# A chunk's LayerNorm centring and its copies, exchanged with the value projection and the value copy, in a macaron transformer kernel

## The chip, the cores and the metric

The kernel runs on one core of one Trainium2 chip. The metric is the device time of one execution in microseconds. The version before takes 900.51 us, the median of 3 runs (898.62 to 901.74).

## The reference

The input is x of 2 sequences x 1024 tokens x 128 features. The program computes a feed-forward-and-attention network twice, with a state-space mixer between:

```
x = x + 0.5 * FFN(layernorm(x))      # "pass one", m = 0 in the kernel
x = x +       MIX(layernorm(x))      # FFT convolution mixer, computed with Toeplitz blocks
x = x + 0.5 * FFN(layernorm(x))      # "pass two", m = 1, the same weights
```

FFN has two layers. Each layer, all in float32:

```
h = shift_token(x); q, k, v = split(h @ wqkv)     # 8 heads of 64
q = l2norm(q) * qs;  k = l2norm(k) * ksc;  rotary with xpos scales
o = local_attention(q, k, v)                      # windows of 64, each looks at itself and the one before
x = x + o @ wo
h = shift_token(x);  h = (h - mean) / sqrt(var + 1e-5) * lg + lb
a, g = split(h @ w1 + b1);  x = x + (a * gelu(g)) @ w2 + b2
```

## The kernel before, in words

Features lie on partitions for everything that is normed or fed forward; tokens lie on partitions for queries, keys and values. A token tile is 128 tokens, a chunk is 512. Each pass runs 32 token tiles (2 layers x 16) through a software pipeline of STEPS = 34 steps, `for k in range(STEPS)`, written out by hand once for each engine (`macaron_pe`, `macaron_act`, `macaron_dve`, `macaron_pool`, `macaron_sync`). Every engine works through its own list in the written order; semaphores tie them together. In step k TensorE runs, in this order: the transposes of tile k-2's queries and keys (`transposes`, L498 and L505), the query and key projections of tile k (`queries_keys`, L475 and L478), in some steps the centring of a chunk (`center_chunk`, which calls `norm_center`, L348), in some the spread of its inverse deviation (L379), the value projection of tile k-1 (`values`, L486), masks and scores of tile k-2 (`scores`, L520 and L531), the transposes of tile k-3's probabilities (L546 and L555), the chunk's variance sums (`norm_var`, L360), the output projection (L592) and the context (`context`, L575). Steps with k % 4 = 1 end with the upward feed-forward matmuls (`ups`, L418), steps with k % 4 = 2 hold the downward ones (L424).

ScalarE in the same step: `query_copy` (L751) and `key_copy` (L757) out of PSUM, then in a centring step `norm_square` (L354, the squares; L355, the copy of the centred chunk), then `value_copy` (L781), the squares of queries and keys (two L765), two copies of transposed probabilities (L772), the exponentials (`exponent`, L800), the context copy (L789), and gelus (L431).

A step is a centring step where `norm_at(m, k)` gives a norm: k = 0, 2, 4 (the outer norm of chunks 1 to 3, from `x_main`) and k = 8, 12, ..., 32 (the inner norm of a chunk of the feed-forward, from `hsh`), so 10 in each pass. The inner one reads `hsh`, the token-shifted chunk, which SyncE makes with two DMAs (`shifted_norm`, L1088) once VectorE has added the fourth residual of the chunk (L925) in step k-1. The centring therefore waits on `s_hsh`. It also waits for its PSUM bank OB to be free (`s_eo`, the context copy of tile k-4), for the norm before it (`s_yn`) and for the chunk that used xa before (`s_fin`). The value projection waits on `s_eq`, the query copy of tile k-2 (of the same step), since both use bank TQ.

Who waits for the results: `norm_var` and VectorE's scaling wait for L355; the DMAs that mix the windows' values (`mix_values`, L1095 and L1096) and the second probability transposes (L555) wait for the value copy; VectorE's `squares_sum` (L912) waits for the L765 squares; `norm_vare` (L368) follows it on VectorE, and `context` (L575) waits for that in a centring step; VectorE's `row_max` (L890) waits for the scores and the exponentials wait for it.

The last chunk of a pass and the four norms of the mixer are centred outside the lines that the change touches.

Of the kernel before, what the change touches and what calls it, by code (L numbers as in the profile page):

```python
# [79 lines left out]
def build(nc, ins, kpad, rotd, out):  # L80
    with ExitStack() as ctx:
# [257 lines left out]
        def live(i):  # L339
            return 0 <= i < RUN  # L340
# [111 lines left out]
        def macaron_pe(pe, m):  # L452
# [203 lines left out]
            for k in range(STEPS):  # L656
                if m == 0 and k == 2:
                    pe.wait_ge(s_mask, 1)
                if live(k - 2):
                    transposes(k - 2)  # L660
                if live(k):
                    queries_keys(k)
                if norm_at(m, k) is not None:
                    center_chunk(k)
                if norm_at(m, k - 1) is not None:
                    spread_chunk(k - 1)
                if live(k - 1):
                    values(k - 1)
                if live(k - 2):
                    scores(k - 2, k)  # L670
                if live(k - 3):
                    prob_transposes(k - 3)
                if downs_at(k) is not None:
                    downs(downs_at(k))
                if norm_at(m, k) is not None:
                    norm_var(pe, norm_at(m, k)[0], OB)
                if m == 0 and k == 3:
                    bias_up()
                if m == 0 and k == 33:
                    norm_var(pe, MIX_N[0], QB)  # L680
                    norm_var(pe, MIX_N[1], KB)
                if live(k - 4):
                    out_project(k - 4, k)
                if live(k - 3):
                    context(k - 3, k)
                if m == 0 and k == 32:
                    pe.wait_ge(s_sqq, RUN)
                    pe.wait_ge(s_sqk, RUN)
                    pe.wait_ge(s_mac, 2)
                    norm_center(pe, MIX_N[0], QB, main(0))  # L690
                    norm_center(pe, MIX_N[1], KB, main(1))
                if m == 0 and k == 33:
                    norm_spread(pe, MIX_N[0], QB)
                    norm_spread(pe, MIX_N[1], KB)
                if ups_at(k) is not None:
                    ups(ups_at(k), k)
# [46 lines left out]
        def macaron_act(act, m):  # L743
            t0, n0, c0 = RUN * m, NORMS * m, LCHUNKS * m

            def query_copy(i):
                t = t0 + i
                act.wait_ge(s_tq, t + 1)
                if t:
                    act.wait_ge(s_sc, t)  # L750
                act.activation(qT, TQ[:, :].rearrange("p (j c) -> p j c", j=4), ACT.Copy).then_inc(s_eq, 1)  # L751

            def key_copy(i):
                t = t0 + i
                act.wait_ge(s_tk, t + 1)
                a, c = K_SLOT[(t % 2, 0)], K_SLOT[(t % 2, 1)]
                act.activation(kT[:, :, a:c + 1:c - a, :], TK[:, :].rearrange("p (j h c) -> p j h c", j=4, h=2),  # L757
                               ACT.Copy).then_inc(s_ek, 1)

            def square(i, bk, at, s_from, s_to):  # L760
                t = t0 + i
                act.wait_ge(s_from, t + 1)
                if t > 1:
                    act.wait_ge(s_ss, t - 1)
                act.activation(sq[t % 2][:, at:at + INNER], bk[:, :], ACT.Square).then_inc(s_to, 1)  # L765

            def prob_copy(i, r, bk, s_from, s_to):
                t = t0 + i
                act.wait_ge(s_from, t + 1)
                if t and r == 0:  # L770
                    act.wait_ge(s_pv, t)
                act.activation(pT[:, r, :, :], bk[:, :].rearrange("p (j c) -> p j c", j=4), ACT.Copy).then_inc(s_to, 1)  # L772

            def value_copy(i):
                t = t0 + i
                act.wait_ge(s_v, t + 1)
                if t > 2:
                    act.wait_ge(s_pv, t - 2)
                if t > 1:
                    act.wait_ge(s_vm[(t - 2) % 3], 32 * ((t - 2) // 3 + 1))  # L780
                act.activation(v[t % 3][:, :, :], TQ[:, :].rearrange("p (h c) -> p h c", h=H),  # L781
                               ACT.Copy).then_inc(s_ev, 1)

            def context_copy(i):
                t = t0 + i
                act.wait_ge(s_pv, t + 1)
                if t:
                    act.wait_ge(s_wo, t)
                act.activation(oT, OB[:, :].rearrange("p (j c) -> p j c", j=4), ACT.Copy).then_inc(s_eo, 1)  # L789

            def exponent(i):
                t = t0 + i
                act.wait_ge(s_mx, t + 1)
                if t:
                    act.wait_ge(s_p1, t)
                if t > 1:
                    act.wait_ge(s_rs, t - 1)
                for r in range(2):
                    for j in range(4):
                        last = act.activation(prob[:, r, j, :], SC[r][:, j * P:(j + 1) * P], ACT.Exp,  # L800
                                              bias=mx[:, 4 * r + j:4 * r + j + 1],
                                              accum_out=esum[:, t % 2, 4 * r + j:4 * r + j + 1])
                last.then_inc(s_exp, 1)

            def gelus(c):
                if m == 0 and c == 0:
                    act.wait_ge(s_bc, 1)
                for u in range(FB):
                    gelu_block(act, c0 + c, u)
                if m == 0 and c == 0:  # L810
                    wf = w_t.rearrange("p c g t -> p c (g t)")
                    act.wait_ge(s_pw, POWER_STEPS)
                    for i in range(2):
                        act.activation(wf[:, i, :], wf[:, i, :], ACT.Sin).then_inc(s_trig, 1)

            if m == 0:
                norm_square(act, n0, OB, norm_dst(0))
            for k in range(STEPS):
                if m == 0 and k == 2:
                    act.wait_ge(s_kz, 16)  # L820
                if m == 0 and k == 1:
                    act.wait_ge(s_mp, 32)
                    act.activation(sm[:, 0, :], prm[:, 0, :], ACT.Exp).then_inc(s_dt, 1)
                if live(k - 2):
                    query_copy(k - 2)
                    key_copy(k - 2)
                    if m == 0 and k == 10:
                        act.activation(grow, grow, ACT.Exp).then_inc(s_mag, 1)
                    elif ups_at(k - 1) is not None:
                        act.activation(spare[:, 1:2], spare[:, 0:1], ACT.Exp)  # L830
                if m == 0 and k == 33:
                    norm_square(act, MIX_N[0], QB, xcols(xa, 0))
                    norm_square(act, MIX_N[1], KB, xcols(xa, 1))
                if norm_at(m, k) is not None:
                    n, outer, c = norm_at(m, k)
                    norm_square(act, n, OB, norm_dst(outer))
                if live(k - 1):
                    value_copy(k - 1)
                if live(k):
                    square(k, QB, 0, s_rq, s_sqq)  # L840
                    square(k, KB, INNER, s_rk, s_sqk)
                if live(k - 3):
                    prob_copy(k - 3, 0, TK, s_p0, s_ep0)
                    prob_copy(k - 3, 1, TQ, s_p1, s_ep1)
                if live(k - 2):
                    exponent(k - 2)
                if live(k - 3):
                    context_copy(k - 3)
                if ups_at(k) is not None:
                    gelus(ups_at(k))  # L850

            cg, n = c0 + LCHUNKS - 2, inner_norm(m, LCHUNKS - 1)
            gelu_block(act, cg, 0)
            prob_copy(RUN - 1, 0, TK, s_p0, s_ep0)
            prob_copy(RUN - 1, 1, TQ, s_p1, s_ep1)
            gelu_block(act, cg, 1)
            context_copy(RUN - 1)
            gelu_block(act, cg, 2)
            norm_square(act, n, QB, y)
            if m == 0:  # L860
                norm_square(act, MIX_N[2], TQ, xcols(xa, 2))
            for u in range(FB):
                gelu_block(act, cg + 1, u)
# [983 lines left out]
```

## Time and profile before

| what | value |
|---|---|
| median of 3 runs | 900.51 us |
| the profiled execution: its own time | 900.52 us |
| the profiled execution: span | 898.6 us |
| granted TensorE clock, mean | 0.979 |
| busy: TensorE / VectorE / ScalarE / GpSimd | 817.5 / 624.9 / 586.5 / 507.9 us |
| pass one, mixer and pass two, about | 0 to 404, 404 to 521, 521 to 898.6 us |

The span is the time from the first to the last instruction; the execution's own time is 1.9 us longer. Busy TensorE time counts modelled matmul ends, and consecutive matmuls overlap in the records, so the start-to-start distance is what one takes of the engine.

### The profile page before, as it was taken

The page shows a single profiled execution, that of the slowest core. Times are in us where ns is not written, and L with a number is a line of the kernel's source. Part 1 is how long each engine was busy: PE and PEld are TensorE (multiplying, and loading weights), DVE is VectorE, ACT ScalarE, POOL GpSimd, SP SyncE. Part 2 cuts the span into 40 slices and gives each one's busy share as a digit, 9 for nine tenths or more (in the row PEclk, how much of TensorE's full clock was granted, in tenths as well). Part 3 has the DMA queues.
Part 4 walks back from the last instruction along what each step waited for, and adds up shares of the span by engine and source line. Part 5 has one row for each costly group of instructions (what it writes and reads, how often), then busy time and mean ns, then how long its engine had stood idle before and what let it go on. Part 6 is the DMA issues. An engine that isn't in the chain of part 4 may idle for free. (4 is left out here: it accounts for less than half of the span.)

```text
span 898.6 us, 22946 instructions
## 1 busy us (share of the span) xinstructions
PE 817.5 (91%) x8866; PEld 542.1 (60%) x8866; DVE 624.9 (70%) x1230; ACT 586.5 (65%) x1749; POOL 507.9 (57%) x239
## 2 busy tenths in 40 slices
PE   4789999999999998988989958999999999999986
PEld 2366656666666666744568625766666666666652
DVE  3799878879998988627153347786776768687532
ACT  1477888787878786614531228877778777878750
POOL 4878848585867676101000058885868676676600
PEclk9999999999999999999989989999999999999998
DMA  6233311111121111046475411121211212121110
GB/s 211 54 81 95 131 36 38 37 36 43 31 48 25 37 25 39 10 113 163 123 219 157 165 36 43 42 47 27 49 33 41 48 25 49 25 49 25 37 37 23
DMA packets 55841, 57.31 MB, mean 64 GB/s; under 512 B 5387, under 2 KB 40629, under 8 KB 55349
## 3 DMA queue, kind: packets, MB, share of 16 engines
q1 hardware_dynamic: 55732, 55.84, 23.7%
q8 instruction: 71, 1.16, 0.6%
q14 instruction: 38, 0.30, 0.1%
HBM read 27.25 MB, written 3.41 MB: 34 GB/s over the span
## 5 line engine op out<-in xcount | busy, mean ns | idle before, releaser
L1036 POOL TENSOR_TENSOR arena<-arena 128x1024 f32<-128x1024 f32 x64 | 151.0, 2360 | 141.8 <-DVE arena L881 140.9
L1043 POOL TENSOR_TENSOR rn<-smax,exp_half 128x16 f32<-128x16 f32 x64 | 187.5, 2930 | 20.3 <-DVE smax L920 18.0
L800 ACT ACTIVATE arena<-bank,mx 128x128 f32<-128x128 f32 x512 | 180.2, 397 | 1.5 <-DVE mx L890 1.5
L374 POOL TENSOR_TENSOR rstd<-vare,exp_half 128x4 f32<-128x4 f32 x28 | 29.4, 1053 | 204.7 <-DVE vare L368 204.7
L1051 POOL TENSOR_TENSOR arena<-arena,rn 128x1024 f32<-128x1024 f32 x64 | 128.9, 2014 | 5.0
L800 ACT ACTIVATION_READ_ACCUMULATOR arena<-bank,mx 128x1 f32 x512 | 122.3, 239 | 0.0
L890 DVE TENSOR_REDUCE mx<-bank 128x4 f32<-128x512 f32 x128 | 82.1, 683 | 25.4 <-PE bank L531 23.6
L879 DVE TENSOR_TENSOR arena<-bank,arena 128x512 f32<-128x512 f32 x128 | 87.4, 683 | 14.4 <-PE bank L475 13.5
L902 DVE TENSOR_TENSOR arena<-arena,rsum 128x512 f32<-128x512 f32 x128 | 94.2, 777 | 2.2
L418 PE MATMUL bank<-arena,w 128*128 128x512 f32 (+1 forms) x192 | 91.6, 624 | 2.5 <-DVE xa L385 0.9
L575 PE MATMUL bank<-arena,vk 128*64 128x64 f32 x2048 | 76.5, 227 | 14.0 <-ACT arena L772 8.2
L765 ACT ACTIVATE arena<-bank 128x512 f32<-128x512 f32 x128 | 72.7, 604 | 24.8 <-DVE arena L881 24.5
L781 ACT ACTIVATE vk<-bank 128x512 f32<-128x512 f32 x64 | 38.4, 600 | 70.8 <-PE bank L486 70.8
L912 DVE TENSOR_REDUCE ssum<-arena 128x16 f32<-128x1024 f32 x64 | 77.3, 1208 | 8.1 <-ACT arena L765 7.6
L575 PEld LDWEIGHTS bank<-arena,vk 128*64 128x64 f32 x2048 | 68.7, 138 | 23.2 <-ACT arena L772 11.4
L772 ACT ACTIVATE arena<-bank 128x512 f32<-128x512 f32 x128 | 69.4, 597 | 10.3 <-PE bank L546 9.1
L438 DVE SCALAR_TENSOR_TENSOR arena<-bank,b1c,arena 128x512 f32<-128x512 f32 (+1 forms) x48 | 34.7, 746 | 59.0 <-ACT arena L431 59.0
L475 PE MATMUL bank<-arena 128*128 128x512 f32 x128 | 68.3, 616 | 7.7 <-issue 3.9
L592 PE MATMUL bank<-arena,wo 128*128 128x128 f32 x512 | 69.1, 278 | 1.5 <-ACT arena L789 1.5
L486 PE MATMUL bank<-arena 128*128 128x512 f32 x128 | 66.7, 603 | 2.4 <-ACT arena L751 2.2
L478 PE MATMUL bank<-arena 128*128 128x512 f32 x128 | 68.5, 618 | 0.0
L592 PEld LDWEIGHTS bank<-arena,wo 128*128 128x128 f32 x512 | 63.3, 192 | 8.5 <-issue 6.8
(171 smaller groups left out, 1495.0 us busy)
## 6 DMA issues: line engine op xcount, KB each, us to landing
vk<-vk SPq DMA_DIRECT2D x128, 128.0 KB, 2.3
arena<-kpad SPq DMA_DIRECT2D x32, 512.0 KB, 7.0
arena<-xa SPq DMA_DIRECT2D x32, 128.0 KB, 2.3
arena<-xb SPq DMA_DIRECT2D x32, 128.0 KB, 2.3
arena<-in_wqkv SPq DMA_DIRECT2D x4, 768.0 KB, 5.0
rotd<-arena SPq DMA_DIRECT2D x1, 2048.0 KB, 7.8
arena<-rotd SPq DMA_DIRECT2D x2, 1024.0 KB, 8.2
x_main<-in_x SPq DMA_DIRECT2D x4, 256.0 KB, 4.1
```

The source lines that it names most:

```text
L418: last = pe.matmul(UP[f][g][0:w, :], w1[:, l, g * HID + at:g * HID + at + w], y, start=True, stop=True)
L575: last = pe.matmul(OB[DH * r:DH * (r + 1), j * P + WIN * w:j * P + WIN * (w + 1)], vv[:, h, :], pT[:, r, j, WIN * w:WIN * (w + 1)], start= ...
L592: last = pe.matmul(WO, wo[:, l, j, :], oT[:, j, :], start=(j == 0), stop=(j == 3), skip_group_check=True)
L765: act.activation(sq[t % 2][:, at:at + INNER], bk[:, :], ACT.Square).then_inc(s_to, 1)
L800: last = act.activation(prob[:, r, j, :], SC[r][:, j * P:(j + 1) * P], ACT.Exp, bias=mx[:, 4 * r + j:4 * r + j + 1], accum_out=esum[:, t % ...
L879: dve.tensor_tensor(o1, src, bc(ta.unsqueeze(1), (P, H, DH)), ALU.mult)
L890: last = dve.tensor_reduce(mx[:, 4 * r:4 * r + 4], SC[r][:, :].rearrange("p (h d) -> p h d", d=P), AX.X, ALU.max, negate=True)
L902: last = dve.tensor_tensor(prob[:, r, :, :], prob[:, r, :, :], bc(rsum[:, 4 * r:4 * r + 4].unsqueeze(2), (P, 4, P)), ALU.mult)
L912: dve.tensor_reduce(ssum[:, :], sq[t % 2].rearrange("p (h d) -> p h d", d=DH), AX.X, ALU.add).then_inc(s_ss, 1)
L1036: pool.tensor_tensor(t1[t % 2], t1[t % 2], t2[t % 2], ALU.add).then_inc(s_add, 1)
L1043: pool.tensor_tensor(rn[:, :], smax[:, t % 2, :], exp_half[:, :], ALU.pow).then_inc(s_rn, 1)
L1051: pool.tensor_tensor(qkn[t % 2].rearrange("p (h d) -> p h d", d=DH), t1[t % 2].rearrange("p (h d) -> p h d", d=DH), bc(rn[:, :].unsqueeze( ...
```

## The change

In each centring step TensorE's centring goes behind the value projection of tile k-1, and ScalarE's squares and copy of the centred chunk go behind the copy of the values. The waits, operands, banks and DMAs are the same. (`spread_chunk(k - 1)` stands between the two on TensorE, but no step has both a centring and a spread.)

```diff
                 if live(k):
                     queries_keys(k)
-                if norm_at(m, k) is not None:
-                    center_chunk(k)
                 if norm_at(m, k - 1) is not None:
                     spread_chunk(k - 1)
                 if live(k - 1):
                     values(k - 1)
+                if norm_at(m, k) is not None:
+                    center_chunk(k)
                 if live(k - 2):
                     scores(k - 2, k)
...
+                if live(k - 1):
+                    value_copy(k - 1)
                 if norm_at(m, k) is not None:
                     n, outer, c = norm_at(m, k)
                     norm_square(act, n, OB, norm_dst(outer))
-                if live(k - 1):
-                    value_copy(k - 1)
                 if live(k):
                     square(k, QB, 0, s_rq, s_sqq)
```

## Rows read from the trace of the kernel before

**Rows 1.** Stretches of pass two: engines' busy time, granted clock, DMA share, GB/s.

```profile
582.00:844.00 262.00, 258.49 (x2644) 171.72 (x2642) 193.49 (x388) 209.44 (x652) 187.99 (x82) 1.00 0.16 37
```

**Rows 2.** TensorE's waits: total us, times, the longest.

```profile
PE bank L348 <- DMA arena<-xb: 7.5, 8, 2.0
```

**Rows 3.** Timeline, TensorE, step 20 of pass one: start, duration, [idle before].

```profile
224.78 1.02 PE L478 MATMUL bank<-arena 128*128 128x512 f32 x2
225.88 1.10 PE L348 MATMUL bank<-arena,consts 128*128 128x512 f32 x2
226.82 1.02 PE L486 MATMUL bank<-arena 128*128 128x512 f32 x2
227.77 0.41 PE L520 MATMUL bank<-masks,ident_bf 64*64 64x512 bf16 x4
```

**Rows 4.** Timeline, TensorE, step 4 of pass one.

```profile
56.82 1.02 PE L348 MATMUL bank<-x_main,consts 128*128 128x512 f32 x2
57.68 1.02 PE L486 MATMUL bank<-arena 128*128 128x512 f32 x2
```

**Rows 5.** Timeline, the shift DMAs' issue and the centring behind them.

```profile
222.93 1.10 SPq L1088 DMA_DIRECT2D arena<-xb  x2
...
631.46 2.19 SPq L1088 DMA_DIRECT2D arena<-xb  x2
...
635.51 1.10 PE L348 MATMUL bank<-arena,consts 128*128 128x512 f32 x2 [1.18 <-DMA arena<-xb]
```

**Rows 6.** Timeline, ScalarE, steps 20 and 21 of pass one.

```profile
224.88 0.67 ACT L751 ACTIVATE arena<-bank 128x512 f32<-128x512 f32 x1
...
227.02 0.60 ACT L354 ACTIVATE arena<-bank 128x512 f32<-128x512 f32 x1 [0.98 <-PE bank L348]
...
228.46 1.11 ACT L765 ACTIVATE arena<-bank 128x512 f32<-128x512 f32 x2
...
237.22 0.60 ACT L781 ACTIVATE vk<-bank 128x512 f32<-128x512 f32 x1 [2.21 <-PE bank L486]
```

**Rows 7.** Timeline, VectorE, step 20 of pass one.

```profile
229.13 1.29 DVE L890 TENSOR_REDUCE mx<-bank 128x4 f32<-128x512 f32 x2 [0.46 <-PE bank L531]
```

**Rows 8.** Timeline, step 7 of pass one, ScalarE and TensorE.

```profile
84.89 0.68 ACT L751 ACTIVATE arena<-bank 128x512 f32<-128x512 f32 x1
...
85.65 1.09 PE L486 MATMUL bank<-arena 128*128 128x512 f32 x2
```

**Rows 9.** Timeline, step 32 of pass one, ScalarE and TensorE.

```profile
354.26 0.68 ACT L751 ACTIVATE arena<-bank 128x512 f32<-128x512 f32 x1
...
355.29 1.10 PE L348 MATMUL bank<-arena,consts 128*128 128x512 f32 x2 [1.82 <-DMA arena<-xb]
...
357.18 0.41 PE L520 MATMUL bank<-masks,ident_bf 64*64 64x512 bf16 x4
...
358.39 0.66 PE L546 MATMUL bank<-consts,arena 128*128 128x128 f32 x4
```

**Rows 10.** Timeline, step 32 of pass two, ScalarE and TensorE.

```profile
844.54 0.66 ACT L751 ACTIVATE arena<-bank 128x512 f32<-128x512 f32 x1
...
845.77 1.10 PE L348 MATMUL bank<-arena,consts 128*128 128x512 f32 x2 [1.97 <-DMA arena<-xb]
...
850.51 0.66 PE L546 MATMUL bank<-consts,arena 128*128 128x128 f32 x4
```

**Rows 11.** Granted clock (third number from the end) in that step.

```profile
847.00:848.00 1.00, 1.00 (x2) 0.00 (x1) 0.00 (x0) 0.99 (x2) 0.55 (x1) 0.50 0.00 0
```

**Rows 12.** Timeline, steps 2 to 4 of pass two, ScalarE and TensorE.

```profile
543.41 1.28 ACT L800 ACT_TABLE_LOAD   x1
...
548.14 1.13 PE L486 MATMUL bank<-arena 128*128 128x512 f32 x2 [0.64 <-ACT arena L751]
...
556.74 0.65 ACT L751 ACTIVATE arena<-bank 128x512 f32<-128x512 f32 x1
...
557.14 1.02 PE L348 MATMUL bank<-x_main,consts 128*128 128x512 f32 x2
```

## The prediction

> **What bounds the kernel now.** I read the stretches first, then TensorE's waits, then the timelines of the centring steps. In pass two from 582 to 844 us TensorE is busy for 258.49 of 262 us at full clock, and VectorE and ScalarE are far from it [rows 1]. So in steady state a step lasts as long as TensorE's list, and only what leaves a hole in that list can be won. The waits name one such hole: 7.5 us in eight places where the centring (L348) waits for the DMAs that shift the chunk [rows 2].
>
> The timelines show that the hole is in more places than the waits name. In step 4 the input needs no shift, and the centring, projection and masks follow at full pace: a 512-column float32 matmul takes 0.86 us of the engine (57.68 - 56.82) [rows 4]. In step 20 the centring should start at 224.78 + 0.86 = 225.64 and starts at 225.88, 0.24 late, and the next matmul comes 0.94 behind it instead of 0.86, a restart cost of 0.08 [rows 3]. No wait is named there, but the DMA is the cause: the centring starts 1.85 us after its second issue ends (222.93 + 1.10 = 224.03), and in pass two's step 12, where the issue ends at 633.65, again 1.86 us after it, at 635.51 [rows 5]. All 14 inner centrings of the steps keep that distance within 0.03 us. The query copy for which the value projection waits is done in step 20 at 225.55 [rows 6], so that projection could already have run.
>
> **The change, part by part.** It adds and removes no instruction and no DMA; SyncE's list is unchanged, and its value-mixing DMAs can only go out earlier, as the value copy is earlier. Two things move.
>
> TensorE: the value projection fills the slot in which the centring stood, the centring starts 0.86 later or when its DMA has landed. A lateness d is won in full up to 0.86, and the restart's 0.08 with it. The 12 centrings of steps 8 to 28 are late by 0.44, 0.64, 0.58, 0.24, 0.25 and 0.24 in pass one, and 0.25, 1.34 (the one at 635.51), 0.26, 0.25, 0.50 and 0.24 in pass two: read like rows 3, start of L348 less start of L478 less 0.86. Eleven give 3.89, the one of 1.34 gives 0.86: 4.75 us. The restart's 12 x 0.08 I set off against a new one: the value projection now has to wait for the query copy, which ends at 225.55, only 0.09 ahead of the slot at 225.64. Step 7 shows what that costs: the copy ends at 85.57, the projection starts on time at 85.65 and lasts 1.09 instead of 1.02 [rows 8], 0.07 each. Bounds: 4.75 with it, 5.6 if it is never paid.
>
> Step 32 has no query projections, and the hole is larger, but not all can be won: the value projection waits for the query copy, which the exponentials ahead of it on ScalarE hold up. In pass one that copy ends at 354.94, the projection starts at about 355.0, the centring at 355.94, the masks 0.95 later at 356.89, against 357.18: 0.3 won [rows 9]. In pass two the copy ends at 845.20, so projection 845.26, centring 846.20, masks 847.15. Before, they would stand 1.89 (357.18 - 355.29) behind the centring's 845.77, at 847.66: 0.5 won [rows 9, 10].
>
> There the clock comes on top. In pass two the granted clock is 0.50 in the microsecond from 847 on, the lower of the two levels (1.2 GHz), after TensorE had stood idle for 1.97 us [rows 10, 11]. From centring to L546 it took 4.74 us; in pass one, after 1.82 us idle and with no fall, 3.10 [rows 9, 10]. The fall costs 1.64. With the change the idle time ends 0.51 earlier, at 1.46 us, shorter than the 1.82 after which it did not fall, so I take the 1.6 as won; the bounds are 0 and 1.64. The Trainium skill (TensorE: Matmul & The Clock Gate, "What's actually happening") says that the gate follows how busy TensorE has recently been and that this watch runs on its own, not from the kernel's start. By that rule a shift of some microseconds can bring a fall or take one away at any of the holes, and the 1.6 would be chance; the two rows differ as it allows.
>
> Two steps lose. In pass two's step 4 the outer input is there at once and the centring started in its slot, 557.14; the query copy ends only at 557.39 [rows 12]. Now the value projection waits for it: about 557.44, centring 0.94 later, masks 559.33 against 557.14 + 1.81 = 558.95: 0.38 lost. In step 2 ScalarE did squares and copy of the centred chunk and then the value copy; now it waits for the later centring (0.86 later) with one copy of 0.48 less to do behind it, so 0.38 later on everything after. There the first table load (543.41) follows ScalarE's squares directly, then the exponentials, and TensorE's next value projection waits 0.64 for the query copy after them [rows 12]. So 0.38 more is lost; bounds 0 and 0.38 for each. Pass one's steps 2 and 4 have slack on ScalarE, and steps 0 have no value projection: nothing.
>
> ScalarE in the steps of rows 3: the value copy falls into the idle 0.98 ahead of the squares of the chunk; these start 227.02 before and at about 227.7 now, as the centring stands at 226.57 and they came 1.14 behind it [rows 3, 6]. The query squares came 1.44 behind the chunk's squares with the value copy between them, now 0.96: 228.66 against 228.46, 0.2 later. The rest of ScalarE's step is about as late as it was, while TensorE is 0.25 ahead. What covers that is the next step, where ScalarE stands idle 2.21 us before the value copy [rows 6]; without it up to 0.3 us in each of 12 steps would go. VectorE's row maximum waits 0.46 for the scores [rows 7] and so follows them up by 0.25. Variance sums come 1.8 us after the chunk's copy ends and keep 0.9 of it.
>
> Sum: 4.75 + 0.3 + 0.5 - 0.38 - 0.38 = 4.8, and 1.6 of clock: 6.4 us. The profiled execution took 900.52, the median of the runs is 900.51, so both give 894.1 us.
>
> **The rivals.** (a) As summed, but with a fall of the clock kept, or another one in its place: only 4.8, 895.7 us. For it: the falls after 1.97 us and not after 1.82 lie close together [rows 9, 10]. (b) The gain is given back: ScalarE, 0.2 later where TensorE is 0.25 earlier, becomes the bound behind the exponentials, or VectorE does. Then only the DMA-named waits of the late steps remain: 0.3 + 0.5 + 0.86 - 0.76 = 0.9, 899.6 us. Against it stand the 2.21 and 0.46 of idle time [rows 6, 7]; in pass one VectorE has additional work in other steps, which leaves less cover. (c) Slower: the value projection, now the first behind the query copy, waits in every step for it, as in pass two's step 4. At 0.38 each, 12 steps cost 4.6 and take the gain away (900.3); it gets slower than before by 0.3% once the copy comes (4.8 + 2.7) / 12 = 0.62 us after the slot, say 904 us. Against it: the copy ended 0.09 ahead of the slot in step 20 [rows 6], and nothing before it on ScalarE is moved within its step. (d) More than summed, 8 to 9 us, if the 0.07 restarts vanish, step 2 and 4 lose nothing and the tail's falls shift away as well: about 892 us.
>
> **How the numbers follow.** Forecast 0.45, with its own range 892.8 to 895; (a) 0.26; (b) 0.14; (c) 0.06, (d) 0.09. 894.1 is the likeliest. From 891.8 to 898.3 the forecast, (a), half of (d) and a part of (b) lie, some 8 in 10. 0.3% is 2.7 us, about what a measurement of this kernel can tell from no change. Faster than 897.8: forecast, (a) and (d), 0.80; within: (b), 0.14; slower: (c), 0.06.
>
> **What would show it.** In the profile after, L486 should follow L478 at 0.86 in steps 8 to 28 and L348 it at 0.86 to 0.94; the wait for the shift DMA should be left in pass two's late step (if its issue is late again) and in the tail, some 1 to 1.5 us in all for the 7.5. Step 20 should be 9.83 us long against 10.08. L781 should start ahead of L354. A new wait of L486 for L751 should appear in the two steps 32 and in pass two's step 4. I would be wrong if the steps behind the centring steps had grown by what these had lost, if L486 waited for L751 in the steady steps, or if falls of the clock stood at new places.

## The result: 891.4 us, 0.9% faster, and the profile after

| | before | after |
|---|---|---|
| median (runs) | 899.57 us (6, 897.0 to 902.39) | 891.41 us (6, 888.36 to 893.23) |
| ratio, 95% interval | 1 | 0.9906, 0.9877 to 0.9934 |
| profiled execution: time, span, granted clock | 900.52, 898.6, 0.979 | 891.91, 890.0, 0.982 |
| L348's wait for the shift DMA | 7.5 us in 8 places | 1.4 us in 2 |

The forecast was 894.1 us with a range from 891.8; the measured median lies 0.4 us below that range, the direction and the order of size are as forecast. The median of before is 1 us lower than that of the first three runs on which the forecast stood.

The same stretch of pass two, in the view by stretches (as in [rows 1]: busy us of TensorE, its weight loads, VectorE, ScalarE and GpSimd, then granted clock, DMA share, GB/s), still shows a TensorE that is nearly never idle:

```profile
582.00:835.00 253.00, 251.27 (x2568) 167.88 (x2560) 188.64 (x380) 204.10 (x629) 182.17 (x80) 1.00 0.17 38
```

TensorE's waits, beside [rows 2]:

```profile
PE bank L575 <- ACT arena L772: 7.9, 7, 1.9
PE bank L486 <- ACT arena L751: 5.6, 4, 1.6
...
PE bank L575 <- DVE vare L368: 2.3, 1, 2.3
...
PE bank L348 <- DMA arena<-xb: 1.4, 2, 1.0
```

The DMA's wait is gone but for the late issue in pass two's step 12 and the last chunk. In its place stands the value projection's wait for the query copy, 2.2 us in two places before and 5.6 in four now, nearly all of the new part in the two steps 32. The 0.24 us by which the other centrings had been late is in neither list, since no wait was named there. It has to be read from the timeline, here TensorE in step 20 of pass one, beside [rows 3]:

```profile
223.68 1.02 PE L475 MATMUL bank<-arena 128*128 128x512 f32 x2
224.54 1.02 PE L478 MATMUL bank<-arena 128*128 128x512 f32 x2
225.40 1.10 PE L486 MATMUL bank<-arena 128*128 128x512 f32 x2
226.34 1.02 PE L348 MATMUL bank<-arena,consts 128*128 128x512 f32 x2
227.29 0.41 PE L520 MATMUL bank<-masks,ident_bf 64*64 64x512 bf16 x4
```

From the first of these lines the distances are 0.86, 0.86, 0.94 and 0.95: no hole, and one restart of 0.08, now on the value projection (1.10 long), as step 7 had shown it. The masks start 3.61 into the step against 3.85 before, and the step is 9.84 long, where 9.83 was forecast. ScalarE and VectorE in the same step, and ScalarE's value copy in the next, beside [rows 6, 7]:

```profile
226.54 0.60 ACT L781 ACTIVATE vk<-bank 128x512 f32<-128x512 f32 x1 [0.73 <-PE bank L486]
227.40 0.60 ACT L354 ACTIVATE arena<-bank 128x512 f32<-128x512 f32 x1 [0.26 <-PE bank L348]
228.37 1.09 ACT L765 ACTIVATE arena<-bank 128x512 f32<-128x512 f32 x2
...
236.74 0.60 ACT L781 ACTIVATE vk<-bank 128x512 f32<-128x512 f32 x1 [2.04 <-PE bank L486]
```

```profile
228.65 1.29 DVE L890 TENSOR_REDUCE mx<-bank 128x4 f32<-128x512 f32 x2 [0.21 <-PE bank L531]
229.86 1.21 DVE L912 TENSOR_REDUCE ssum<-arena 128x16 f32<-128x1024 f32 x1
...
231.19 0.16 DVE L368 TENSOR_SCALAR vare<-bank 128x4 f32<-128x4 f32 x1
```

The row maximum has followed the scores up, its wait down from 0.46 to 0.21. The query squares stand 4.69 into the step against 4.54 before, 0.15 later (forecast: 0.2 on the clock of before), and 2.04 of the next step's idle time are left.

The lengths of the steps, each from one start of L475 to the next, are so regular that they say more than the totals. These are worked out from the timelines of the profiles (p1, p2: the pass):

```
                          before  before again   after  after again
p1 step 12                 10.48      10.42       9.84      9.85
p1 step 20                 10.08      10.09       9.84      9.84
p1 step 21 (with the ups)  13.50      13.50      13.50     13.50
p2 step 3                  10.80      10.82      11.15     10.43
p2 step 4                   9.85       9.86      10.16     10.17
p2 step 12                 11.18      10.09      10.33     10.00
p2 step 20                 10.09      10.07       9.78      9.77
p1 steps 8 to 30, sum     251.75     252.47     249.42    249.41
p2 steps 8 to 30, sum     245.30     244.29     242.68    242.36
p1 steps 0 to 7, sum       74.37      76.17      76.32     75.31
p2 step 31 to the end      60.30      60.39      58.20     56.98
```

("Again" are the first two experiments; the end is that of VectorE's last instruction.) From step 8 to step 30 only the centring steps have changed; the steps behind them keep their length to 0.01, so nothing is given back there. The outer steps differ by more between two profiles of one kernel than between the kernels, and so do the places of the falls of the clock: from 63 to 70 us the granted clock is 0.53 in the second profile of before and 1.00 in the first.

Step 32 of either pass, TensorE and ScalarE, beside [rows 9, 10]; the second group is pass two:

```profile
353.30 0.68 ACT L751 ACTIVATE arena<-bank 128x512 f32<-128x512 f32 x1
...
354.03 1.13 PE L486 MATMUL bank<-arena 128*128 128x512 f32 x2 [1.53 <-ACT arena L751]
355.00 1.02 PE L348 MATMUL bank<-arena,consts 128*128 128x512 f32 x2
...
357.16 0.66 PE L546 MATMUL bank<-consts,arena 128*128 128x128 f32 x4
...
838.76 1.12 PE L486 MATMUL bank<-arena 128*128 128x512 f32 x2 [1.47 <-ACT arena L751]
839.72 1.02 PE L348 MATMUL bank<-arena,consts 128*128 128x512 f32 x2
...
841.89 0.66 PE L546 MATMUL bank<-consts,arena 128*128 128x128 f32 x4
```

The wait of L486 has taken the place of L348's, shorter by the time from the query copy's end to the landing, and in pass two the matmuls behind it are at full speed: from L486 to L546 3.13 us in both passes. Before, from L348 to L546, the same matmuls took 4.74 in pass two.

### The profile page after: what moved, and what is told of

Same layout as the page of the kernel before. It is cut to its first block and busy times, and to the rows that moved or that the text cites. A ratio compares the mean times of both kernels' runs of the same rounds, so it can differ in the third digit from the quotient of the medians.

```text
span 890.0 us, 22946 instructions
## 1 busy us (share of the span) xinstructions
PE 812.6 (91%) x8866; PEld 539.7 (61%) x8866; DVE 625.4 (70%) x1230; ACT 588.0 (66%) x1749; POOL 508.5 (57%) x239
## 5 line engine op out<-in xcount | busy, mean ns | idle before, releaser
L800 ACT ACTIVATION_READ_ACCUMULATOR arena<-bank,mx 128x1 f32 x512 | 126.8, 248 | 0.0
L475 PE MATMUL bank<-arena 128*128 128x512 f32 x128 | 70.9, 637 | 7.7 <-issue 3.9
L486 PE MATMUL bank<-arena 128*128 128x512 f32 x128 | 67.1, 606 | 5.9 <-ACT arena L751 5.6
L478 PE MATMUL bank<-arena 128*128 128x512 f32 x128 | 69.3, 624 | 0.0
```

Of the source, the lines that this page charges most:

```text
L475: pe.matmul(QB[:, :], x, wqkv[:, l, 0:INNER], start=True, stop=True).then_inc(s_q, 1)
L478: pe.matmul(KB[:, :], x, wqkv[:, l, INNER:2 * INNER], start=True, stop=True).then_inc(s_k, 1)
L486: pe.matmul(TQ[:, :], hs[:, s * P:(s + 1) * P], wqkv[:, l, 2 * INNER:3 * INNER], start=True, stop=True).then_inc(s_v, 1)
```

## Experiments

### The kernels before and after once more: how much of the time is the clock

Neither is edited.

> The kernel before, unchanged, to get the granted clock of each of its executions beside its time. If the spread of the times is the clock (theory A: falls to 1.2 GHz at holes whose place varies from run to run), time and mean granted clock lie on one line, as they do in the six runs of the kernel after (0.979: 893.2 us, 0.988: 888.4 us, that is 0.53 us for each 0.001). If the spread is something else (theory B), they don't. Ratio to before 1.000 in either case.

> The changed kernel, unchanged. Theory A: at equal granted clock it is 5.0 to 6.5 us faster than the kernel before (4.94 in steps 8 to 28, 0.3 and 0.5 in steps 32, less what steps 2 and 4 of pass two lose), and the rest of the 8.2 us measured is clock. Theory B: at equal clock it is 8 us or more faster, so that the steps hold a gain that I did not sum.

Before: 899.06 us (12 runs) against 898.82 of the executions of before that were taken beside this group of experiments, ratio 0.9995 (0.9974 to 1.0017). After: 892.13 (6 runs), ratio 0.9915 (0.9892 to 0.9939). Each execution's time beside its mean granted clock:

```
                 executions  mean time  mean clock  time at clock 0.980
before               74       899.11     0.9798       899.0 +- 0.2
after                12       891.54     0.9828       892.9 +- 0.2
```

The last column moves every execution along one slope of 0.49 us for 0.001, fitted within the kernels of this study together. The line is not as tight as theory A had it (the correlation is -0.74 for before and -0.89 for after), so a fall of the clock does not cost the same everywhere. Fitted alone, before gives 0.60 and after 0.39. But the order is clear: 6.0 us of the gain stand at equal clock, and 3.0 thousandths of clock carry the other 1.5. The 6.0 lies in theory A's range of 5.0 to 6.5; how it compares with the steps follows in the section on the prediction.

### TensorE's half alone, ScalarE's half alone

```diff
# TensorE's half: only this of the change
-                if norm_at(m, k) is not None:
-                    center_chunk(k)
...
+                if norm_at(m, k) is not None:
+                    center_chunk(k)
# ScalarE's half: only this
+                if live(k - 1):
+                    value_copy(k - 1)
...
-                if live(k - 1):
-                    value_copy(k - 1)
```

> Only TensorE's centring is moved; ScalarE still squares and copies the centred chunk before it copies the values. Theory 1 (the whole gain is the hidden wait for the shift DMA on TensorE): within 1 us of the changed kernel; ScalarE's query squares are 0.49 us later in each centring step than in the changed kernel, which the following step's idle time of 2 us takes. Rival 2 (ScalarE's exchange is what keeps ScalarE off the path): the 0.49 reaches the exponentials' consumers in the step behind, 12 x 0.3 to 0.5, so 4 to 6 us slower than the changed kernel.

> Only ScalarE's order is exchanged; TensorE still centres first. ScalarE then waits for the value projection, which itself waits behind the late centring: its query squares start 0.9 us later than before in each centring step. Theory 1: no gain, 0 to 2 us slower than before. Rival 2: if ScalarE's lateness reaches TensorE, 12 x 0.5, 6 us slower than before.

TensorE's half: 896.25 us, ratio 0.9966 (0.9945 to 0.9986), 4 us slower than the changed kernel. ScalarE's half: 902.23 us, 1.0027 (1.0007 to 1.0046). So neither half is the change. My theory 1 fell for the first, and the rival's price was met by another mechanism than it named: the step behind (13.50) kept its length, the centring step itself is longer, 10.04 against 9.84. ScalarE, VectorE and TensorE in step 20 of TensorE's half (its step starts at 223.97):

```profile
228.66 0.60 ACT L781 ACTIVATE vk<-bank 128x512 f32<-128x512 f32 x1
...
229.13 1.11 ACT L765 ACTIVATE arena<-bank 128x512 f32<-128x512 f32 x2
...
230.34 1.22 DVE L912 TENSOR_REDUCE ssum<-arena 128x16 f32<-128x1024 f32 x1
...
231.68 0.16 DVE L368 TENSOR_SCALAR vare<-bank 128x4 f32<-128x4 f32 x1
...
231.98 1.17 PE L575 MATMUL bank<-arena,vk 128*64 128x64 f32 x32 [0.23 <-DVE vare L368]
```

The query squares start 5.16 into the step (4.69 in the changed kernel), so VectorE's sum of squares starts at 6.37 (6.18), the variance behind it at 7.71 (7.51), and the context, which waits for the variance, at 8.01 (7.81): 0.20 in each of 12 steps, 2.4 us. Step 3 of pass two is longer by another 1 to 1.7 us (12.14 against 10.43 to 11.15), but this profile has a fall of the clock there (granted clock 0.50 from 546 to 549) and neither profile of the changed kernel has, so that part isn't shown to be the half's. In ScalarE's half a centring step takes 10.28 against the 10.08 of before, by the same chain: the context at 8.26 with the wait for the variance named again. Twelve times 0.2 is 2.4 us; the whole, 3.4 by the medians, lies between what theory 1 (0 to 2) and the rival (6) allowed.

### The shift landing later, before and after

```diff
-                for half in range(2):
-                    rows = slice(half * 64, half * 64 + 64)
+                for at_row, n_rows in ((0, 32), (32, 32), (64, 64)):
+                    rows, half = slice(at_row, at_row + n_rows), at_row // 64
                     sp.dma_start(hsh[rows, :], xb[rows, at - half:at - half + CHUNK]).then_inc(s_hsh, 16)
# and 48 for 32 in both waits on s_hsh
```

> The kernel before, with the shift of each chunk issued as three DMAs in place of two (the first 64 rows as 32 and 32), so that the last one is issued and lands about 0.5 us later; the bytes are the same. Theory 1 (the landing sets the centring's start): each centring step of steps 8 to 28 is 0.5 longer, so 12 x 0.5, and steps 32 and the last chunks add 0.5 each: 7 to 8 us slower than the kernel before. Rival (the late centring is due to something else and the wait is only the last name on it): within 1 us of the kernel before.

> The changed kernel with the same three DMAs. Theory 1: the centring stands 0.94 later in the step, the landing at 2.46 us into a step of usual lateness is still ahead of 2.66, so these steps keep their 9.84; only the steps whose issue is late and the last chunks pay, 1 to 2 us slower than the changed kernel, and so some 12 us faster than the kernel before with the same DMAs. Rival: 5 us or more slower than the changed kernel.

Before with three DMAs: 908.9 us, 1.0116 (1.0082 to 1.0151), 9 slower than before. After with three: 896.62, 0.9959 (0.9938 to 0.9979), 4.5 slower than after, and 12.3 faster than before with the same DMAs, as forecast. Step 20 of both, the first group before, the second after:

```profile
230.41 1.10 PE L348 MATMUL bank<-arena,consts 128*128 128x512 f32 x2 [0.79 <-DMA arena<-xb]
```

```profile
225.44 1.09 PE L486 MATMUL bank<-arena 128*128 128x512 f32 x2
226.40 1.10 PE L348 MATMUL bank<-arena,consts 128*128 128x512 f32 x2
```

In the first the centring starts 2.68 into the step (step start 227.73) and the step is 10.79 long, 0.71 more than before; in the second it starts 2.68 into the step too, which is only 0.02 behind its slot, and the step is 9.93, 0.09 more than after. The landing sets the start where it is last, and the value projection hides 0.86 + 0.08 of it. In before with three DMAs all twelve centrings of steps 8 to 28 now carry the DMA's name, each 1.84 to 1.90 behind the end of SyncE's last issue. The delay came out at 0.7 us where I had put 0.5: three issues take SyncE 1.81 us where two took 1.10. SyncE in both kernels, before first:

```profile
226.74 1.81 SPq L1088 DMA_DIRECT2D arena<-xb  x3
```

```profile
222.73 1.81 SPq L1088 DMA_DIRECT2D arena<-xb  x3
```

Both kernels lost more than forecast, 9 for 7 to 8 and 4.5 for 1 to 2. The second is not far from the rival's 5, but it is no sign for it: steps 8 to 28 carry 3.1 of the 4.5, 1.15 of that in one step of pass one whose three issues took 2.86 (10.99 long).

### VectorE's variance ahead of the sum of squares

The chain found in TensorE's half asks for its own test: cut it, and see whether the time comes back.

```diff
+                if norm_at(m, k) is not None:
+                    norm_vare(dve, norm_at(m, k)[0], OB)
                 if live(k):
                     squares_sum(k)
                     clip(k)
-                if norm_at(m, k) is not None:
-                    norm_vare(dve, norm_at(m, k)[0], OB)
```

> TensorE's half alone, as before, and on VectorE the variance (L368) of a centring step ahead of the sum of squares and the clip, not behind them. The 0.20 by which a centring step of the half is longer than in the changed kernel, I now put down to a chain inside the step: value copy late, query squares 0.47 later on ScalarE, so VectorE's sum of squares 0.19 later, the variance behind it, the context (which waits for it). Theory V: with the variance ahead that chain is cut, centring steps fall from 10.04 to 9.6 or 9.8, 3 to 5 us faster than the half alone. Rival R: the half loses elsewhere (the copies of probabilities, the exponentials); the steps stay at 10.0 and the time within 1 us of the half alone.

> The changed kernel with the variance ahead of the sum of squares. In its centring steps the context starts 1.24 behind the output projection where a plain step has 0.99. Theory V: that 0.25 is the wait for the variance too: centring steps go from 9.84 to 9.59, 14 x 0.25, 3 to 3.5 us faster than the changed kernel. Rival R: the sum of squares, 0.5 later, makes GpSimd's power and scaling late and the gain is given back: within 1 us of the changed kernel, or slower.

> The kernel before with nothing changed but VectorE's variance ahead of the sum of squares. In the changed kernel that gave 7.0 us: 2.4 in the centring steps from 8 on (14 x 0.16, rounded), the rest in steps 0 to 7 of both passes, where the context waits for the variance by up to 2.3 us. If the two edits are independent: 6 to 7 us faster than the kernel before, about 892.5, with centring steps of 9.92. If the variance helps only once the centring is out of the way of the late DMA: 4 us or less, steps still 10.08.

TensorE's half with it: 884.83 us, 0.9841 (0.9806 to 0.9876), so the half is level with the whole once the variance no longer stands behind the squares. It is 11 us faster than the half alone, where theory V had 3 to 5. The changed kernel with it: 884.8, 0.9839 (0.9812 to 0.9867), 7 us faster than the changed kernel, where I had 3 to 3.5. Before with it: 892.85, 0.9935 (0.9913 to 0.9957), 6.7 faster than before, with step 20 at 9.95 in place of 10.08, so the two edits add up. Step 20 of the changed kernel with the edit (step start 219.94):

```profile
226.50 1.14 PE L592 MATMUL bank<-arena,wo 128*128 128x128 f32 x8
226.67 0.16 DVE L368 TENSOR_SCALAR vare<-bank 128x4 f32<-128x4 f32 x1 [0.48 <-PE bank L360]
226.79 1.22 DVE L912 TENSOR_REDUCE ssum<-arena 128x16 f32<-128x1024 f32 x1
...
227.56 1.20 PE L575 MATMUL bank<-arena,vk 128*64 128x64 f32 x32
```

The context stands 1.06 behind the output projection (1.24 before the edit; a plain step has 0.99), and the centring steps are 9.68 in place of 9.84: theory V, with 0.16 each where I had 0.25. That is 2 us in 12 steps. The larger part lies where I had not looked: steps 0 to 7 take 72.7 us in place of 76.3 and 75.3 in pass one (step 4 alone 10.60 in place of 14.6) and 67.2 in place of 69.6 and 68.0 in pass two. There TensorE waited for L368 by up to 2.3 us, the entry in the list of waits above; with the edit that entry is gone. Step 4 of pass one, the changed kernel first, then with the edit:

```profile
60.12 1.14 PE L592 MATMUL bank<-arena,wo 128*128 128x128 f32 x8
63.59 2.00 PE L575 MATMUL bank<-arena,vk 128*64 128x64 f32 x32 [2.33 <-DVE vare L368]
```

```profile
59.90 1.14 PE L592 MATMUL bank<-arena,wo 128*128 128x128 f32 x8
61.72 1.17 PE L575 MATMUL bank<-arena,vk 128*64 128x64 f32 x32 [0.68 <-ACT arena L772]
```

The context stands 3.47 behind the output projection in the first and 1.82 in the second: 1.65 of step 4's 4.0 us is the wait. Another 1.66 is clock: in the changed kernel the granted clock is 0.50 from 63 us on, and from the context to the next L475 takes 3.69 in place of 2.03. With the edit the fall comes earlier and is half as long, in step 3, which is 12.92 in place of 11.21. So part of what these steps gain is a shorter fall. It need not come each time: the fall in these steps of pass one is the short one in three of the four profiles with the variance moved and in five of the ten without.

### The exchange left out of the outer steps, or out of step 32

```diff
# in both places of the change
+                late = k >= 8          # first kernel and third;   late = k < 32 in the second
```

Where `late` is false the old order holds. The third kernel has VectorE's variance moved as well.

> The changed kernel with the old order in the outer norms' steps (0, 2, 4); only the steps from 8 on are exchanged. The prediction charged 0.38 us each to steps 2 and 4 of pass two. The trace of the changed kernel shows step 4 longer by 0.31 (10.16 against 9.85) and step 3, behind step 2, anywhere from 10.43 to 11.15 against 10.8. Theory: step 4 of pass two back at 9.85, the whole 0.3 to 0.7 us faster than the changed kernel, less than a measurement can tell. Rival: the early steps are where the changed kernel lost more (pass one's steps 0 to 7 took 76.3 us in its profile and 74.4 in that of before), so 1.5 to 2.5 us faster.

> The changed kernel with the old order in step 32 of both passes. Prediction's terms: 0.3 and 0.5 us lost by the order, and 1.7 more where the clock falls behind the longer idle time of pass two's step 32, as it did in three of the four profiles with the old order of TensorE and in none of the six with the new one. Theory: 2.0 to 2.5 us slower than the changed kernel, a fall to 1.2 GHz in step 32 of pass two in its profile, mean granted clock over its runs 0.001 to 0.002 lower. Rival: the fall is chance, 0.8 us slower and the clock's mean the same.

> Candidate for the best: exchange in the steps from 8 on only, variance ahead of the sum of squares in all. Against the changed kernel with the variance ahead (884.8): 0.3 faster from step 4 of pass two, 884.5, not to be told from it; if the exchange in the outer steps costs more where the variance no longer hides it, 883 to 884.

Without the exchange in the outer steps: 889.58 us, 0.9905 (0.9875 to 0.9936), not to be told from the changed kernel by its time. The steps tell: step 4 of pass two back to 9.86 (10.17), step 3 at 10.13 (10.43), 0.6 us in all, and nothing in pass one. With the variance moved too: 886.91, 0.9863 (0.9833 to 0.9893), with 9.61 and 10.07 against 10.02 and 10.42 in those steps; this (883 to 884.5 were expected) and the 884.8 of the same kernel without that exception cannot be told apart. The best is a tie between these two and TensorE's half with the variance moved, 1.4 to 1.6% faster than before.

With the old order in step 32: 893.86, 0.995 (0.9928 to 0.9971), 2 us slower than the changed kernel, and a mean clock of 0.9804 over its 12 runs against 0.9828. The profile is that of the slowest of the 12 and has the fall in both passes. Its pass two's step 32, in TensorE's timeline and in the view by stretches (granted clock third from the end):

```profile
841.52 1.67 PE L348 MATMUL bank<-arena,consts 128*128 128x512 f32 x2 [1.97 <-DMA arena<-xb]
842.99 1.92 PE L486 MATMUL bank<-arena 128*128 128x512 f32 x2
```

```profile
842.00:843.00 1.00, 1.00 (x3) 0.35 (x2) 0.00 (x0) 0.00 (x0) 1.00 (x1) 0.50 0.00 0
843.00:844.00 1.00, 1.00 (x3) 0.33 (x1) 0.00 (x0) 0.77 (x2) 0.31 (x1) 0.50 0.00 0
```

The fall is back. Over all profiles of the study, TensorE's old order shows it in step 32 of pass two in five of six and in that of pass one in three of six; the new order shows it in none of eight, in either pass. So the fall goes with the order, and the rival of pure chance falls. It is not certain with the old order, and the length of the hole alone does not decide it. In pass one the hole was 1.8 us in five profiles, and a fall followed in two; the third fall came after 2.56, with three DMAs. In pass two the longest hole but one, in ScalarE's half, was followed by none (the granted clock is 1.00 from 845 to 850):

```profile
845.01 1.10 PE L348 MATMUL bank<-arena,consts 128*128 128x512 f32 x2 [2.35 <-DMA arena<-xb]
```

Whether the shorter hole of the new order (1.46 to 1.53 us) or what runs behind it keeps the fall away, no run separates. A fall in pass one costs as much as one in pass two: from L348 to L546 4.74 us in the kernel with the old step 32, against 3.10 before.

## Why the prediction was right in its mechanism and missed its range

**What bounds the kernel** held: from step 8 to step 30 the gain lies in holes of TensorE's list, and steps of other kinds kept their length to 0.01 us. That the centring's start follows the landing also where no wait is named was shown by the three-DMA kernels. One reading was too tight: in steps 8 and 12 of pass one the centring starts 1.90 and 2.01 after the end of the issue, so not all 14 keep the 1.85 within 0.03.

**The centrings of steps 8 to 28**, 4.75 us, bounds 4.75 and 5.6: measured 4.7 to 5.3 between single profiles, 5.0 between their means (steps 8 to 30 of both passes: 497.05 and 496.76 before, 492.10 and 491.77 after), most of the spread from how late SyncE's issue happens to be. In pass one the restart of 0.08 moved to the value projection as summed; in pass two, where the query copy ends 0.07 earlier, it is smaller (the centring at 2.59 in place of 2.66), which is the 0.2 above my sum.

**Steps 32**, 0.3 and 0.5: in pass one the lead grew from 0.96 to 1.23 across the step (L546 at 358.39 and 357.16), 0.27. In pass two the order's own part is the idle time's 1.97 less 1.47. **The clock** there, 1.6: right, by the kernel with the old step 32, and right in its size, 1.64. I had given rival (a), a fall kept or another in its place, 0.26. What the sum put at nothing was the same fall in pass one: the one profile that I had showed none there, and three of six with that order do.

**Steps 2 and 4 of pass two**, 0.38 each lost: the kernel without the exchange there shows 0.30 and 0.31, with the variance moved 0.35 and 0.41.

**ScalarE**: its half of the change I had described as only moving things into idle time. Without it the gain is 4 us smaller. The 0.2 that I counted for the query squares would have been 0.6 without the exchange, and what it meets is not the next step's idle time, as I had it, but VectorE's sum of squares in the same step, with the variance and the context behind. In the changed kernel the squares end 0.4 us before that sum of squares starts, so the forecast did not suffer, but that was luck: the cover that I named was the wrong one.

**Where the number went wrong.** The step that failed is the last of the sum, 900.5 less 6.4, in both of its terms. The base: 900.5 was the median of three executions; 74 executions of that kernel have a mean of 899.1 and range from 893.05 to 904.00. That is 1.4 of the 2.7 us by which the forecast missed. The gain: 6.4 against 7.6 by the means of all executions (899.11 less 891.54) and 8.2 by the medians of the result. The order's own part was nearly right: 4.95 + 0.27 + 0.5 - 0.6 = 5.1 in steps, where the sum had 4.8. The clock term was too small because it counted one pass. Weighed by how often the fall stands in the profiles, five and three of six with the old order and none with the new, step 32 is worth 8/6 x 1.64 = 2.2 us of clock on the mean of many executions, an estimate from few profiles. Together that is 7.3 of the 7.6. The rest can't be placed: the falls of the clock at the pass's start, at its end and in the mixer shift from execution to execution.

The same estimate reconciles this with the 6.0 at equal clock: 8/6 of a fall, each lacking 1.7 us of clock, are 2.5 of the 3.0 thousandths; at the mean slope of 0.49 they count for 1.2 us, at their own price for 2.2, and the difference of 1 is about what 6.0 has more than 5.1. By this reckoning the kernel with the old step 32 should be 3.0 us slower than the changed kernel; by the means it is 2.4 (893.98 against 891.54), at 2.4 thousandths less of clock.

The range treated the median as exact to some tenths, where six executions of one kernel spread over 5 us, most of it with the clock. A low end of about 890 would have been honest. The measured 891.4 lies nearest to rival (d), 892, but most of that rival's reasons are not what happened: the restart vanished in some steps of pass two only, and steps 2 and 4 did lose 0.6. Rival (b) was also priced too low, at 0.9: by its own condition all five centrings with a named wait would remain, 0.44 + 0.64 + 0.58 + 0.86 + 0.50 = 3.0 and not 0.86.

## What to carry to other kernels

When the engine that bounds a kernel waits for a transfer in mid-list, put work that is ready in front of the waiting instruction, and look for the lateness in start-to-start distances: seven of the twelve waits here carried no name. Then follow the consumers of the engine whose order you change until you reach one that the bounding engine waits for; here that was a 0.16 us instruction queued behind a 1.2 us one; moving it was worth as much as the change itself, part of it by a shorter fall of the clock. Before comparing with one median, compare the granted clocks of the executions.

## What the runs showed of the hardware

In a short fall of TensorE's granted clock to 1.2 GHz some 1.7 us of clock are missing, the sum of what the granted clock lacks to 1 over the stretches of 1 us (1.71 from 841 to 846 us in the kernel with the old step 32); in the longest, from 63 to 70 us in the changed kernel, 3.4. What a short fall costs in time depends on its place: 1.64 us in step 32; 2.5 at the end of pass one, where from step 31 to pass two's first step takes 176.25 with a fall and 173.75 without, in the two profiles of the changed kernel; nothing in the mixer of TensorE's half, 173.76 for the same stretch with a fall. Most of the spread between executions goes with the clock: 899.1 us at 0.9798 and 891.5 at 0.9828 in the mean, 0.5 us for each 0.001. A hole of one size need not have one outcome: in step 32 of pass one the clock stayed full in the profile of before, after 1.82 us, and went to 0.50 in that of the kernel with the old step 32, after 1.81; in pass two a hole of 1.97 was followed by a fall and one of 2.35 was not. The Trainium skill (TensorE: Matmul & The Clock Gate, "What's actually happening") says that the gate's watch runs on its own and not from the kernel's start. These different outcomes are what one would expect by that; no run shows the watch itself.

Of the shift's DMAs the issue costs SyncE by the instruction and not by the byte. The two issues take 1.10 us [rows 5] and the three of the later experiments 1.81, for the same 128 KB in all, and the centring step of before gets longer by the same 0.71 (10.79 against 10.08).
